# A Flamingo block with six local-attention layers on one core: fewer transfer issues a tile, a new order of the stages, norms by row

**Trace summary.** The page is one execution under the profiler, slowest core; times in us unless marked ns, Lnnn a source line. Parts: engine busy times, 40 slices in busy tenths (PEclk is TensorE's granted clock), DMA queues, the critical chain, the costliest instruction groups (busy, mean ns, idle before and its releaser), DMA issues.

```text
span 1685.5 us, 54080 instructions
## 1 busy us (share of the span) xinstructions
PE 1537.1 (91%) x19782; PEld 890.5 (53%) x19782; DVE 1449.2 (86%) x2549; ACT 1186.1 (70%) x1865; POOL 1132.3 (67%) x932
## 2 busy tenths in 40 slices
PE   4478999999999999999999999999999999999956
PEld 3134555555555555555555555555555555555533
DVE  5578788999999999999999999999999999999633
ACT  2257687787787787787787787787787787787620
POOL 5367676776767777767677677777777677676510
PEclk8699999999999999999999999999999999999978
DMA  4001221211222112232121231121231121221120
GB/s 121 6 16 42 61 68 36 48 43 43 74 71 45 42 41 45 70 75 45 38 45 44 61 85 44 35 50 42 60 82 45 37 52 38 50 63 38 39 46 25
DMA packets 132035, 84.72 MB, mean 50 GB/s; under 512 B 60798, under 2 KB 104956, under 8 KB 131964
## 3 DMA queue, kind: packets, MB, share of 16 engines
q1 hardware_dynamic: 131964, 83.81, 20.9%
HBM read 18.18 MB, written 1.05 MB: 11 GB/s over the span
## 4 chain that ended last, share of the span: by engine, by line
PE 31%; DVE 20%; issue 11%; SPq 10%; ACT 3%; POOL 2%; DMA 2%; DVEq 1%; ACTq 0%; POOLq 0%
PE px L605 7%; PE po L662 5%; PE px L619 4%; SPq L345 4%; DVE t L900 4%; DVE ss L870 3%; PE px L625 3%; DVE t L885 3%; PE pm L727 2%; PE pm L719 2%; SPq L373 2%; DVE ssum L906 2%; DVE pd L849 2%; SPq L363 2%; DMA pE<-pd 2%
## 5 line engine op out<-in xcount | busy, mean ns | idle before, releaser
L1050 POOL TENSOR_TENSOR t<-t 128x1024 f32<-128x1024 f32 x192 | 453.8, 2363 | 15.8 <-DVE t L900 15.8
L605 PE MATMUL px<-wqkv,xstage 128*128 (+1 forms) x768 | 386.1, 615 | 29.6 <-DVE t L900 25.4
L1057 POOL TENSOR_TENSOR qkr<-t,rn 128x1024 f32<-128x1024 f32 x192 | 361.5, 1905 | 8.4 <-PE px L619 7.9
L1078 POOL TENSOR_TENSOR ex<-ex,rsum 128x1024 f32<-128x1024 f32 x96 | 182.8, 1904 | 248.4 <-DVE rsum L911 248.4
L885 DVE TENSOR_TENSOR t<-px,tab 128x512 f32<-128x512 f32 x384 | 262.9, 685 | 91.7 <-ACT sq L464 48.8
L464 ACT ACTIVATE sq<-px 128x512 f32<-128x512 f32 x384 | 226.8, 591 | 108.5 <-PE px L605 104.4
L900 DVE TENSOR_TENSOR t<-px,tab 128x512 f32<-128x512 f32 x384 | 261.0, 680 | 0.0
L605 PEld LDWEIGHTS px<-wqkv,xstage 128*128 128x128 f32 x768 | 135.9, 191 | 210.8 <-issue 111.1
L619 PE MATMUL px<-ident,qkr 128*128 128x128 f32 x1536 | 218.6, 279 | 19.3 <-DVE t L900 12.6
L507 ACT COPY qT<-px 128x512 f32<-128x512 f32 x192 | 108.0, 587 | 171.6 <-PE px L619 171.4
L619 PEld LDWEIGHTS px<-ident,qkr 128*128 128x128 f32 x1536 | 170.6, 141 | 102.7 <-issue 51.2
(11 more groups left out here) (126 smaller groups left out, 2017.3 us busy)
## 6 DMA issues: line engine op xcount, KB each, us to landing
pT<-pd SPq DMA_DIRECT2D x672, 64.0 KB
wqkv<-in_L_ffn_Wqkv_dram SPq DMA_DIRECT2D x36, 256.0 KB, 3.1
vE<-vb SPq DMA_DIRECT2D x288, 32.0 KB, 1.9
xstage<-xst SPq DMA_DIRECT2D x96, 64.0 KB, 1.9
pE<-pd SPq DMA_DIRECT2D x288, 16.0 KB, 1.9
wo<-in_L_ffn_Wo_dram SPq DMA_DIRECT2D x6, 512.0 KB
w<-in_L_ffn_W_dram SPq DMA_DIRECT2D x6, 341.0 KB, 3.5
x<-in_x_dram SPq DMA_DIRECT2D x4, 256.0 KB, 3.5
```

What stands on the lines that cost most here:

```text
L605: pe.matmul(X[c % 2][:, :], xstage[:, p.u, :], w, start=True, stop=True).then_inc(qk_done, 1)
L1050: pool.tensor_tensor(t1[:, n.u % 2, ks], t1[:, n.u % 2, ks], t2[:, ks], ALU.add)\
L1057: pool.tensor_tensor(qkr[:, k * INNER:(k + 1) * INNER].rearrange("p (a d) -> p a d", d=DH), t1[:, n.u % 2, k * INNER:(k + 1) * INNER].rear ...
```

**Old kernel.**

- time, median of 3 runs: 1684.41 us (1684.19 to 1688.16)
- profiled execution: 1687.34 us, span 1685.5 us
- TensorE busy: 1537.1 us (91%)
- VectorE busy: 1449.2 us (86%)
- ScalarE busy: 1186.1 us (70%)
- GpSimd busy: 1132.3 us (67%)
- transfer queue: 131964 packets, 83.81 MB, 20.9% of 16 engines
- share of the chain that ended last: TensorE 31%, VectorE 20%, issue 11%, SyncE's queue 10%

**Task.**

```python
x = x + tanh(g_xattn) * xattn(layernorm(x), ctx, Wq, bq, Wk, bk, Wv, bv)
y = layernorm(x)
for i in range(6):
    q, k, v = split(shift_tokens(y) @ Wqkv[i])           # 16 heads of 64
    q, k = l2norm(q) * q_scale[i], l2norm(k) * k_scale[i]
    q, k = rotary(q, scale), rotary(k, 1 / scale)
    p = softmax(mask(8 * q @ look_back(k).T))            # windows of 32: own and the one before
    y = (p @ look_back(v)) @ Wo[i] + y
    n = layernorm(shift_tokens(y)) * ln_g[i] + ln_b[i]
    a, gate = split(n @ W1[i] + b1[i])
    y = (a * gelu(gate)) @ W2[i] + b2[i] + y
x = x + tanh(g_ffn) * y
```

**Modification.** The edge operands are copied in one issue each: `pE` by a source with overlapping strides from `pbef`, a probability tile with zeros between the heads, `vE` in two alternating buffers; with the seven of `pT`, nine issues a tile. Heads are stored in another order to suit. The waits and lags of all engines' lists are new. The norms ahead of step 0 are worked row by row, staging of a tile waits for its own row alone, half of the rotary tables are built after the softmax of the cross attention, and the kept `x1` goes to `out` in the meantime and comes back into `xend` (its SBUF is lent to the weights). The final sums of rows 0 to 2 run among the last steps.

```diff
-        pd = sb("pd", [P, 2, H, WIN])
+        pown = sb("pown", [P, H, WIN])
+        pbef = sb("pbef", [P, H, QW * WIN])
-        vE = sb("vE", [P, 2, 2, DH])
+        vE = sb("vE", [P, 2, 2, 2, DH])
+        x1 = wqkv[:, 1, 0:NT * D].rearrange("p (t d) -> p t d", d=D)
+        xend = wqkv[:, 0, 0:NT * D].rearrange("p (t d) -> p t d", d=D)
...
# SyncE
-            sp.wait_ge(y0_copied, 2 * B)
+            for b in range(B):
+                sp.wait_ge(x1_set, b + 1)
+                sp.dma_start(out[b].rearrange("(t p) d -> p t d", p=P),
+                             x1[:, b * UN:(b + 1) * UN, :]).then_inc(x1_kept, 16)
...
+                    else:
+                        sp.wait_ge(y0_copied, 2 * (m // UN + 1))
...
 # spread_edge
-                        sp.wait_ge(pd_set, 2 * (v + 1))
+                        sp.wait_ge(pd_set, 2 * v + 1)
-                        heads = pd[0:WIN, 0, :, :].rearrange("p (a b k) i -> p a b k i", a=2, b=2)
-                        for k in range(QW):
-                            sp.dma_start(pE[k * WIN:(k + 1) * WIN, :, :, k, :], heads[:, :, :, k, :]).then_inc(pE_in, 16)
+                        runs = pbef[0:WIN, :, :].rearrange("p h i -> p (h i)")[:, 0:QW * 480]
+                        src = bass.AP(runs.tensor, runs.offset, [list(runs.ap[0]), [480, QW], [1, 512]])
+                        sp.dma_start(pE[:, :, :, :, :].rearrange("p b a k i -> p (b a k i)"), src).then_inc(pE_in, 16)
 # spread_p
+                    for w in range(1, QW):
+                        sp.dma_start(pT[(w - 1) * WIN:w * WIN, w, :, :],
+                                     pbef[w * WIN:(w + 1) * WIN, :, 0:WIN]).then_inc(pT_in, 16)
+                    sp.wait_ge(pd_set, 2 * (v + 1))
+                    for w in range(QW):
+                        sp.dma_start(pT[w * WIN:(w + 1) * WIN, w, :, :],
+                                     pown[w * WIN:(w + 1) * WIN, :, :]).then_inc(pT_in, 16)
 # stack_v
-                        sp.wait_ge(weighed, 4 * v)
-                        vals = vb[P - WIN:P, v % UN - 1, :].rearrange("p (b k a d) -> p b k a d", b=2, k=QW, a=2)
-                        for k in range(QW):
-                            sp.dma_start(vE[k * WIN:(k + 1) * WIN, :, :, :], vals[:, :, k, :, :]).then_inc(vE_in, 16)
+                        if g or u == 3:
+                            sp.wait_ge(edge_done, 4 * (edges_until(v - 2) if u == 3 else edges_until(v - 4 if u == 2 else v - 2)))
+                        vals = vb[P - WIN:P, u - 1, :].rearrange("p (k c) -> p k c", k=QW)
+                        sp.dma_start(vE[:, u % 2, :, :, :].rearrange("p b a d -> p (b a d)"), vals).then_inc(vE_in[u % 2], 16)
...
                 do_tile(6, spread_p)
-                do_tile(6, spread_edge)
-                do_tile(5, stack_v)
                 do_tile(0, stage_tile)
+                do_tile(4, stack_v)
+                do_tile(5, spread_edge)
...
# TensorE: the stages of every tile in their new order (those of a row left out here)
+                do(at, 6, weigh)
+                do(at, 3, turn, 0)
                 do(at, 3, turn, 1)
...
                 do(at, 0, project_qk, 1)
...
                 do(at, 3, score)
                 do(at, 0, project_qk, 2)
                 do(at, 0, project_qk, 3)
...
                 do(at, 5, weigh_edge)
-                do(at, 5, weigh)
-                do(at, 2, turn, 0)
...
# VectorE: ahead of step 0, by row
+            def norm_rows(k, dst):
+
+                for b in range(B):
+                    stats16(k, b)
+                    if b:
+                        norm16(k, b - 1, dst)
+                norm16(k, B - 1, dst)
...
# VectorE: the stages of every tile in their new order (those of a row left out here)
+                do(at, 4, subtract_max, 1)
+                do(at, 1, sum_squares, 1)
+                do(at, 1, floor_squares)
                 do(at, 0, rope_cos, 0)
                 do(at, 0, rope_sin, 0)
                 do(at, 0, rope_cos, 1)
                 do(at, 0, rope_sin, 1)
+                do(at, 3, row_max, 0)
+                do(at, 4, sum_exp)
+                do(at, 4, invert_sum)
+                do(at, 0, rope_cos, 2)
+                do(at, 0, rope_sin, 2)
+                do(at, 0, rope_cos, 3)
+                do(at, 0, rope_sin, 3)
+                do(at, 1, invert_root)
+                do(at, 3, row_max, 1)
+                do(at, 4, turn_p, 0)
+                do(at, 4, turn_p, 1)
+                do(at, 3, subtract_max, 0)
+                do(at, 0, sum_squares, 0)
...
# GpSimd
-            for l in range(L):
+            for l in range(L // 2):
                 scale_tables(l)
-            pool.wait_ge(xs_ve, 2)
-            pool.tensor_tensor(rs16[:, :], ve16[:, :], mhalf[:, 0:1].to_broadcast([P, NT]), ALU.pow).then_inc(xs_rstd, 1)
+            pool.wait_ge(xp, 1)
+            for l in range(L // 2, L):
+                scale_tables(l)
+            for b in range(B):
+                invert16(1, b)
...
+                do(at, 2, over_norm, 0)
                 do(at, 2, over_norm, 1)
...
-                do(at, 1, over_norm, 0)
```

More of the change, by code:

```diff
@@ L78, in build @@
         M = [bank("pm0"), bank("pm1")]
+        Y = M + O
+        Z = (X, S)
         wqkv = sb("wqkv", [P, 2, 3 * INNER])
@@ L136, in build @@
         y0 = early_o[:, 2 * N:2 * N + NT * D].rearrange("p (t d) -> p t d", d=D)
[L138 removed]
+        early = sq[:, 2 * INNER - 10 * NT:2 * INNER]
         st16 = early[:, 0:6 * NT].rearrange("p (t k) -> p t k", k=6)
@@ L157, in build @@
         x_in = [sem(f"x_in{b}") for b in range(B)]
-        xw_in, const_in, rope_in = sem("xw_in"), sem("const_in"), sem("rope_in")
+        xw_in, xb_in, const_in, mask_in, rope_in = (sem(n) for n in
+                                                    ("xw_in", "xb_in", "const_in", "mask_in", "rope_in"))
         wqkv_in, wo_in, w1_in, w2_in = sem("wqkv_in"), sem("wo_in"), sem("w1_in"), sem("w2_in")
@@ L172, in build @@
         y_back = sem("y_back")
+        x1_kept, x1_back = sem("x1_kept"), sem("x1_back")
         staged = [sem(f"staged{u}") for u in range(UN)]
@@ L198, in build @@
         pT_in = sem("pT_in")
-        pE_in, vE_in = sem("pE_in"), sem("vE_in")
+        pE_in = sem("pE_in")
+        vE_in = [sem(f"vE_in{k}") for k in range(2)]
         edge_done = sem("edge_done")
@@ L239, in build, with run @@
         LAST = 15
-        def run(eng, step):
+        TURN_AT, ADD_AT = (4, 4, 6), (5, 5, 7)
+        def run(eng, step, first=None, last=None):
             for g in range(GL):
                 for u in range(UN):
+                    if first and g == 0 and 0 < u < B:
+                        first(u)
                     step(Pos(g, u))
@@ L250, in run @@
                 step(Pos(G + k // UN, k % UN))
+                if last:
+                    last(k)
         def ahead(at, k):
@@ L286, in _ @@
             sp.dma_start(cx, ctx_in.rearrange("b s d -> (b s) d")).then_inc(xw_in, 16)
[L287 to L292, removed]
+            sp.dma_start(bvb, bv.partition_broadcast(P)).then_inc(xb_in, 16)
+            sp.dma_start(bqk[:, 0:1], bq.unsqueeze(1)).then_inc(xb_in, 16)
+            sp.dma_start(bqk[:, 1:2], bk.unsqueeze(1)).then_inc(xb_in, 16)
+            sp.dma_start(gates[:, 0:1], g_xattn.partition_broadcast(P)).then_inc(xb_in, 16)
+            sp.dma_start(gates[:, 1:2], g_ffn.partition_broadcast(P)).then_inc(xb_in, 16)
+            sp.dma_start(maskf[:, :, :], masks).then_inc(mask_in, 16)
             sp.dma_start(ropeb[:, :, :, :], rope).then_inc(rope_in, 16)
@@ L319, in _ @@
             load_w2(0)
-            sp.wait_ge(y0_copied, 2 * B)
+            for b in range(B):
+                sp.wait_ge(x1_set, b + 1)
+                sp.dma_start(out[b].rearrange("(t p) d -> p t d", p=P),
+                             x1[:, b * UN:(b + 1) * UN, :]).then_inc(x1_kept, 16)
             def step(n):
                 def stage_tile(m):
+                    if m >= UN:
+                        sp.wait_ge(v_done, 2 * (m - UN + 1))
                     if m >= NT:
                         sp.wait_ge(xst_set, 2 * (m // UN - B + 1))
-                    if m >= UN:
-                        sp.wait_ge(v_done, 2 * (m - UN + 1))
+                    else:
+                        sp.wait_ge(y0_copied, 2 * (m // UN + 1))
                     b, u = m // UN % B, m % UN
                     sp.dma_start(xstage[:, u, :], xst[:, b, u * P:(u + 1) * P]).then_inc(staged[u], 16)
-                def spread_p(v):
-                    if v == 0:
-                        sp.wait_ge(pT_zero, 2)
-                    sp.wait_ge(pd_set, 2 * (v + 1))
-                    if v >= 1:
-                        sp.wait_ge(weighed, 4 * v)
[L342 to L346, removed]
                 def edges_until(v):
@@ new lines, in spread_edge, with spread_p @@
+                        src = bass.AP(runs.tensor, runs.offset, [list(runs.ap[0]), [480, QW], [1, 512]])
```

(222 more changed lines are left out.)

48 lines of the change are left out of this document (10 added, 38 removed).

**After the run.** The edit cost 1.2% of the run time.

The changed kernel takes 1703.99 us (median of 6 runs, 1700.16 to 1710.47) against 1684.38 us for the kernel before on the same chip: ratio 1.0116, 95% interval 1.0094 to 1.0139. It is slower by 1.2%, where a gain of 3% was forecast.

What follows compares the result with a forecast made beforehand. TensorE was taken to bound the steady part, busy 580 of 600 us. Steady part -22, start -11, end -15 and sums -2 gave -50 us, so 1635 us, range 1602 to 1668.

Steps and rivals of the forecast that it cites:

- the steady part: From 230 to 1590 us, TensorE-bound: at most some 44 us of idle time to win, half counted, -22 us.
- The start: Before the first rotary work: row-by-row staging, overlapped reciprocal roots and table work moved off the softmax, about 11 us sooner.
- The end: Last tiles and final sums: -15 us from edge data leaving the chain, -2 us from sums moved up.
- edge transfers that leave the chain of the last tiles: Between last edge products: vE and pE leave, about 7 us for each of three tiles, less 2 for scattered reads: -15 us.
- the sums moved up: At the end: the sums of three rows, moved up, give perhaps 2 us.
- The way to end slower that was named: Scattered pT transfers, or VectorE and TensorE waiting for each other, cost 1 us in each of 96 tiles: about 1750; slower 0.07.
- the strongest rival: In the gate's step: new order itself costs the time, GELU behind exponentials, root behind last square; 1700 to 1710 us, no chance given.

**Why the prediction was wrong.**

**Main cause.** The change made TensorE's instruction list ahead of its row loop 76 instructions shorter, and at its new place the loop, 1745 instructions long, is read again in each pass: 202 reads of 16 KB instruction blocks in the run instead of 40, nine for each of 18 jumps back. The jump itself lasted 3.6 to 4.5 us instead of 0.2, and TensorE stood still for up to 2.6 us behind it. With 76 idle instructions put ahead of the loop and nothing else altered, the changed kernel took 1635.96 us instead of 1703.99, with 41 block reads: 68 us. The reverse holds too: with 100 idle instructions ahead of its loop, the kernel before took 1761.18 us instead of 1683.03.

**The step that failed** is the first one: that, as no matrix product is added, the steady part (from about 230 us on) can only win idle time back, forecast at -22 us. From the first projection of row 3 to the last projection of all it went from 1332.2 to 1396.7 us, +64.5. Loading TensorE's own instructions was no term of the sum. With the loop at its old place the same stretch took 1319.1 us, -13.1, so even then the term was over-sized by 9 us. In the 18 passes of the loop, TensorE's idle time fell from 38.4 to 22.4 us, a little under the half that was counted on, but its busy time rose from 1109.4 to 1117.0 us on the same number of products at the full clock; the runs do not show why.

**The start** was forecast to be 11 us earlier. The first rotary work moved from 61.1 to 46.1 us, -15: under-sized by 4 us, in the right direction. From the first projection to that of row 3, while the pipeline fills, another 17.5 us were won (175.5 to 158.0), for which the sum had no term.

**The end** was forecast to be 17 us shorter, 15 of it from edge transfers that leave the chain of the last tiles, 2 from the sums moved up. From the last projection to the end it went from 119.6 to 104.0 us, -15.6, all of it before the last edge product (77.1 to 60.3 us); behind that, where the sums stand, 42.5 us became 43.7, so the 2 us for the sums are not seen. The last edge products stand 9.0 and 10.5 us apart instead of 15.2 and 16.9: about 6.3 us less for a tile, where 7 less 2 for the 128-byte pieces of the probability transfers was expected.

**The way to end slower that was named** (scattered transfers, or engines that wait for each other, 1 us in each tile) is not what happened. Packets under 512 bytes rose from 60,798 to 164,606, yet the products that need the scattered probabilities waited 4.3 us for them in the whole run. An order that waits for itself was the strongest rival, since most of the lost time fell in the one step with GELU and the gate; moving the loop without moving a stage took that step from 19.4 to 16.0 us, which rules it out as the main cause.

What the new order is worth by itself is small in the loop: 63.3 us a row against 63.8 before, 0.5 us for each of 18 rows. The gain of the change with the loop back at its old place, -47 us (1683.03 to 1635.96), comes from the start (first projection 12.4 us earlier in that run), the rows while the pipeline fills (17.9 us), the loop (8.4 us) and the end (13.2 us); the two profiled executions lie 52.2 us apart. That this total meets the 1635 us of the forecast is partly luck: the rows while the pipeline fills, which had no term, make up for a steady part and an end that gave less than forecast.

**What to carry to other kernels.**

A loop over many instructions can have a cost that no data wait shows: look at the row of the instruction queue on the page, and at "issue" waits that recur at the first instruction behind a jump. If that queue's reads grow with the passes of the loop, try the loop at other places in the list, with idle instructions put where the engine stands idle anyway, before judging the change that brought it about. The number has to be tried: here 76 instructions removed the loss, 20 did not, and 100 brought it to a kernel that was free of it. A new order that looks slower in one step only should first be compared with the same step where it is written out without a loop.

**What the runs showed of the hardware.**

The kernel before has a loop of 1743 instructions of 64 bytes (109 KB) on TensorE. From its first jump back on it ran 18 passes without one instruction read; when it began 100 instructions later, 14 of its 18 jumps back brought nine reads of 16 KB each and four brought none. The Trainium skill, page "Runtime: NRT & Kernel Launch", section "Instruction fetch mechanics", gives TensorE an instruction store of 128 KiB for 2048 instructions, refilled in blocks of 16 KiB. The trace agrees with the block: 3.31 MB in 202 reads. The same section says that a taken branch whose target is not in the current two-page window waits until that page is fetched. The trace agrees that a jump with reads around it waits: 3.6 to 4.5 us in the changed kernel, against 0.2 us where no read follows. The section also calls the prefetch purely sequential and says that there is no instruction cache that gains from locality. Here the measurement decides: this loop, 6.8 blocks long, was kept from pass to pass.

That the loop touches seven blocks in one place and eight in the other, and that with a block read ahead eight no longer fit, is a guess from the body's length of 6.8 blocks. It is not shown, since no trace tells where the blocks begin, and by itself it does not account for the four jumps without a read.

One read took 0.9 to 2.1 us in the trace of the changed kernel. A pass lost 3.9 us against the same kernel with 76 idle instructions ahead of its loop: 2.2 us on average are the stop at the jump, 1.2 us are products that ran longer, with the granted clock at 0.98 of its full level over the loop instead of 1.00, and the rest is other idle time.
